# Destination blocks rounded up to four tiles: 148 steps of two half groups in place of 160, in an edge-message and relational graph network

### What does this kernel compute?

```python
# message layers, three times; _mlp is silu(x @ W1 + b1) @ W2 + b2
msg_in = jnp.concatenate([h[src], h[dst], edge_attr], axis=1)
msg = _mlp(msg_in, W1e, b1e, W2e, b2e)
agg = segment_sum(msg, dst) / max(degree, 1)
h = h + _mlp(jnp.concatenate([h, agg], axis=1), W1n, b1n, W2n, b2n)
...
# relational layers, three times, relu behind the first two
seg = edge_type * n_nodes + dst
agg = segment_sum(x[src], seg) / max(count, 1)        # 4 relations x 3125 nodes
x = x @ root + b + einsum('rni,rio->no', agg, W)
...
x = layernorm(x + result)                             # behind each trio
```

### Which lines change?

A destination block is rounded up to four tiles, and the worst case becomes 148 groups of 8 tiles. A group then has two halves of 4 tiles, each with a destination block of its own: it has two destination addresses, its sums are kept apart by half, and the accumulators are added to half by half. In relational passes a step makes two accumulations in PSUM, one for each half, each taken out by its own ScalarE copy; VectorE adds the second part to the first for both halves (128x512), and GpSimd adds the third and then each half to its accumulator. On TensorE the loads of the next group's addresses stand ahead of the message sums, and the operand addresses of the next group are computed behind the sums of this one, except at the end of each loop body of four.

```diff
+HT = 4
-    NG = -(-((E + KEYS * (P - 1)) // P + NB * (GT - 1)) // GT)
+    NG = -(-((E + KEYS * (P - 1)) // P + NB * (HT - 1)) // GT)
...
-            t, at = carve(at, W3)
-            msum.append(t)
+            t, at = carve(at, 2 * W3)
+            msum.append(t.rearrange("p (h w) -> p h w", h=2))
...
@@ GpSimd, message passes: both halves joined, then added one by one @@
-                    pool.tensor_tensor(part[:, 0:HID], part[:, 0:HID], part[:, HID:2 * HID], ALU.add
+                    pool.tensor_tensor(part[:, :, 0:HID], part[:, :, 0:HID], part[:, :, HID:2 * HID], ALU.add
                                        ).then_inc(part_step, 1)
...
-                    at = macc[:, bass.ds(to, HID)]
-                    pool.tensor_tensor(at, at, part[:, 0:HID], ALU.add).then_inc(added, 1)
+                    for h in range(2):
...
+                        at = macc[:, bass.ds(to[h], HID)]
+                        pool.tensor_tensor(at, at, part[:, h, 0:HID], ALU.add
+                                           ).then_inc(part_step if h == 0 else added, 1)
...
@@ GpSimd, relational passes @@
-                        pool.wait_ge(acc_read, done(m))
+                        pool.wait_ge(parts_joined, done(k * NG + g))
...
-                        pool.tensor_tensor(part[:, :, 0:HID], part[:, :, 0:HID], part[:, :, HID:2 * HID], ALU.add
+                        both = part.rearrange("p h r m f -> p (h r) m f")
+                        pool.tensor_tensor(both[:, :, 0, :], both[:, :, 0, :], both[:, :, 2, :], ALU.add
                                            ).then_inc(part_step, 1)
-                        pool.wait_ge(part_step, 2 * m + 1)
-                        pool.tensor_tensor(part[:, :, 0:HID], part[:, :, 0:HID], part[:, :, 2 * HID:K3], ALU.add
-                                           ).then_inc(part_step, 1)
-                        pool.wait_ge(part_step, 2 * m + 2)
-                        pool.tensor_tensor(at, at, part[:, :, 0:HID], ALU.add).then_inc(added, 1)
+                        for h in range(2):
+                            pool.wait_ge(part_step, steps + 1 + h)
+                            at = acc[:, bass.ds(to[h], R * HID)].rearrange("p (r f) -> p r f", r=R)
+                            pool.tensor_tensor(at, at, part[:, h, :, 0, :], ALU.add
+                                               ).then_inc(part_step if h == 0 else added, 1)
...
@@ ScalarE, relational passes: one copy for each half @@
+                def keep_sums(g, u, h, l=l):
+                    if h == 0:
+                        act.wait_ge(added, done(l * NG + g - 2))
+                    act.wait_ge(summed, done(half(l, g, h)))
+                    act.copy(part_sum[u % 2][:, h, :, :, :].rearrange("p r m f -> p r (m f)"),
+                             accp[h].rearrange("p (r w) -> p r w", r=R)[:, :, 0:K3]).then_inc(acc_read, 1)
...
+                    def keep(g, u, sums=2):
+                        if sums > 1:
+                            keep_sums(g - 3, (u + 1) % 4, 1)
+                        keep_gathered(g, u, 0)
+                        if sums > 0:
+                            keep_sums(g - 2, (u + 2) % 4, 0)
+                        keep_gathered(g, u, 1)
...
@@ TensorE @@
+                def rows_of(u, ahead, l=l):
+
+                    off = [pe.snap(r, min_val=0, max_val=SPAN * ROWW * (NS - 1)) for r in tile_regs[u % 2]]
+                    rows = [(table_flat[:, bass.ds(o, K3)], table_next[:, bass.ds(o, K3)]) for o in off]
...
+                    if ahead:
+                        for pair in rows:
+                            for ap in pair:
+                                pe.lower_ap(ap)
...
+                def sum_relation(g, u, j, l=l):
+
+                    h, r = divmod(j, R)
+                    if j == 0:
+                        pe.wait_ge(oh_made, done(g + (l - LAYERS) * NG))
+                        pe.wait_ge(gat_read, done(2 * (l * NG + g) + 1))
+                    if r == 0:
+                        pe.wait_ge(acc_read, done(half(l, g, h) - 2))
+                    for t in range(HT * h, HT * h + HT):
+                        ins = pe.matmul(accp[h][:, 256 * r:256 * r + K3], oh4[u][:, t, r * P:(r + 1) * P],
+                                        gb[u][:, t, :], start=t % HT == 0, stop=t % HT == HT - 1)
+                    if r == R - 1:
                         ins.then_inc(summed, 1)
...
                             turn_dst_hots(g, u)
+                            load_places(g + 1, u + 1)
                         if not known or g >= LAG:
                             sum_messages(g - LAG, (u + 4 - LAG) % 4)
-                        if gathers:
-                            load_places(g + 1, u + 1)
...
+                    return rows_of(u + 1, True) if gathers and not last else None
...
@@ VectorE, relational passes @@
+                def join_parts(g, u, l=l):
+                    dve.wait_ge(acc_read, done(half(l, g, 1)))
+                    part = part_sum[u % 2].rearrange("p h r m f -> p (h r) m f")
+                    dve.tensor_tensor(part[:, :, 0, :], part[:, :, 0, :], part[:, :, 1, :], ALU.add
+                                      ).then_inc(parts_joined, 1)
...
+                    def hots_and_parts(g, u, parts=True):
+                        for h in range(2):
+                            if parts and h == 0:
+                                join_parts(g - 4, u)
+                            type_hots(g, u, h)
```

More of the change, by code:

```diff
@@ L45, in gnn_kernel @@
     QUADS = NG // 4
-    TP = NT // P
+    TP = 2 * -(-NT // (2 * P))
+    NTP = TP * P
     GP = NG // 2
@@ L382, in done, with rel_half, half @@
             return n + 1 + PRE
+        def rel_half(l, g, h):
+            return 2 * ((l - LAYERS) * NG + g) + h
+        def half(l, g, h):
+            return LAYERS * NG + rel_half(l, g, h)
         block = ctx.enter_context(nc.Block())
@@ L554, in add_sums @@
                     part = msum[u % 2]
-                    reg = pool.alloc_register(f"macc_at{l}_{u}_{isinstance(g, int)}")
-                    pool.load([reg], places[0:1, bass.ds(ROW * g + GT + 1, 1)])
-                    to = pool.snap(reg, min_val=0, max_val=REC * (NB - 1))
+                    regs = [pool.alloc_register(f"macc_at{l}_{u}_{h}_{isinstance(g, int)}") for h in range(2)]
+                    pool.load(regs, places[0:1, bass.ds(ROW * g + GT + 2, 2)])
+                    to = [pool.snap(reg, min_val=0, max_val=REC * (NB - 1)) for reg in regs]
                     pool.wait_ge(acc_read, done(n))
@@ L592, in _ @@
                     for u in range(4):
[L593 to L596, removed]
-                        pool.wait_ge(acc_read, done(m))
+                        g = 4 * i + u
+                        m = (LAYERS + k) * NG + g
+                        steps = 3 * LAYERS * NG + 2 * (k * NG + g)
@@ L598, in _ @@
+                        regs = [pool.alloc_register(f"acc_at{k}_{u}_{h}") for h in range(2)]
+                        pool.load(regs, places[0:1, bass.ds(ROW * g + GT + 4, 2)])
+                        to = [pool.snap(reg, min_val=0, max_val=R * HID * (NB - 1)) for reg in regs]
+                        part = part_sum[u % 2]
+                        pool.wait_ge(parts_joined, done(k * NG + g))
                         pool.wait_ge(added, done(m - 1))
-                        at = acc[:, bass.ds(to, R * HID)].rearrange("p (r f) -> p r f", r=R)
@@ L610, in _ @@
+                        for reg in regs:
+                            pool.free_register(reg)
         @block.scalar
@@ L722, in keep_msums, with keep_gathered @@
                     act.wait_ge(summed, done(n))
-                    act.copy(msum[u % 2][:, 0:w], accp[u % 2][:, 0:w]).then_inc(acc_read, 1)
-                def keep_gathered(g, u, l=l):
+                    act.copy(msum[u % 2][:, :, 0:w],
+                             accp[u % 2][:, 0:2 * W3].rearrange("p (h w) -> p h w", h=2)[:, :, 0:w]
+                             ).then_inc(acc_read, 1)
+                def keep_gathered(g, u, h, l=l):
                     n = l * NG + g
[L727 to L739, removed]
+                    if h == 0:
+                        act.wait_ge(summed, done(half(l, g - 4, 1)))
+                    act.wait_ge(gathered, done(2 * n + h))
+                    act.copy(gb[u % 4][:, 4 * h:4 * h + 4, :],
+                             gat[:, 1024 * h:1024 * h + 1024].rearrange("p (j w) -> p j w", j=4)
+                             [:, :, 0:K3]).then_inc(gat_read, 1)
+                def keep_sums(g, u, h, l=l):
+                    if h == 0:
+                        act.wait_ge(added, done(l * NG + g - 2))
+                    act.wait_ge(summed, done(half(l, g, h)))
+                    act.copy(part_sum[u % 2][:, h, :, :, :].rearrange("p r m f -> p r (m f)"),
+                             accp[h].rearrange("p (r w) -> p r w", r=R)[:, :, 0:K3]).then_inc(acc_read, 1)
                 if l < LAYERS:
@@ L756, in _ @@
                 else:
```

(84 more changed lines are left out.)

106 lines of the change are left out of this document (48 added, 58 removed).

### Where does the old version spend its time?

How to read it: one execution, slowest core, us unless ns; L and a number is a source line. 1 busy time by engine, 2 the same in 40 slices (tenths; PEclk the granted TensorE clock), 3 DMA queues, 4 the chain that set the end, 5 groups by cost and what they waited for, 6 DMA issues and landing times.

```text
span 5828.7 us, 173701 instructions
## 1 busy us (share of the span) xinstructions
PE 4717.0 (81%) x47638; PEld 4041.8 (69%) x47639; DVE 3973.2 (68%) x9658; ACT 2768.2 (47%) x4407; POOL 3418.3 (59%) x4499
## 2 busy tenths in 40 slices
PE   2666666660477777888888888899999999999998
PEld 2444444440366665777767777699999999999997
DVE  6444444440599996777767777688866888578885
ACT  1111111102466665777767777455554555455553
POOL 0777777771377774555535555466654666456663
PEclk9999999995799998999999999899998999899997
DMA  8111111117899995777757777244432444234441
GB/s 329 29 29 29 29 29 29 29 28 225 300 343 344 341 344 212 266 264 265 265 174 265 264 264 263 81 132 133 133 112 91 133 133 133 87 113 132 133 133 56
DMA packets 358468, 975.43 MB, mean 167 GB/s; under 512 B 71168, under 2 KB 83796, under 8 KB 358411
## 3 DMA queue, kind: packets, MB, share of 16 engines
q1 hardware_dynamic: 317352, 946.00, 48.8%
q0 software_dynamic: 38400, 28.13, 2.7%
q10 hardware_dynamic: 2658, 0.51, 0.0%
HBM read 774.54 MB, written 199.06 MB: 167 GB/s over the span
## 4 chain that ended last, share of the span: by engine, by line
PE 56%; POOL 22%; issue 10%; DMA 4%; another core or an unknown queue 2%; ACT 2%; DVE 2%; POOLq 2%; SPq 0%; ACTq 0%; DVEq 0%
PE sums L986 21%; POOL recs L526 15%; PE gat L943 11%; PE gat L944 10%; PE gat L947 4%; PE sums L977 4%; POOL arena L546 3%; DMA arena<-recs 3%; PE sums L957 2%; ACT arena L716 2%; POOL arena L549 2%; PE gat L1069 1%; DMA recs<-arena 1%; POOL arena L561 1%
## 5 line engine op out<-in xcount | busy, mean ns | idle before, releaser
L943 PE MATMUL gat<-table,arena 128*128 x7680 | 1905.8, 248 | 346.2 <-DVE arena L1350 167.3
L944 PE MATMUL gat<-table,arena 128*128 x7680 | 1908.9, 249 | 0.0
L986 PE MATMUL sums<-arena 128*128 128x192 bf16 x15360 | 1887.2, 246 | 0.0
L1366 DVE TENSOR_SCALAR arena<-iota_s,meta_t 128x512 bf16<-128x512 int16 x3840 | 1524.5, 470 | 361.7 <-PE sums L986 361.7
L986 PEld LDWEIGHTS sums<-arena 128*128 128x128 bf16 x15360 | 1325.2, 98 | 0.0
L526 POOL DMA_INDIRECT recs<-arena x800 | 952.2, 1190 | 377.5 <-issue 377.5
L730 ACT CAST arena<-gat 128x768 bf16<-128x768 f32 x960 | 767.0, 799 | 809.1 <-PE gat L944 809.1
L943 PEld LDWEIGHTS gat<-table,arena 128*128 128x128 bf16 x7680 | 744.3, 97 | 528.4 <-issue 458.6
L947 PE MATMUL gat<-table,arena 128*128 x3840 | 951.3, 248 | 0.0
L549 POOL TENSOR_TENSOR arena<-arena 128x512 bf16<-128x512 f32 x480 | 522.5, 1089 | 697.0 <-ACT arena L716 696.7
L1350 DVE TENSOR_TENSOR arena<-arena,gat 128x256 f32<-128x256 f32 x1920 | 811.9, 423 | 65.8
(11 more groups left out here) (184 smaller groups left out, 6391.4 us busy)
## 6 DMA issues: line engine op xcount, KB each, us to landing
arena<-hots_d SPq DMA_DIRECT2D x320, 768.0 KB, 4.5
arena<-hots_d SPq DMA_DIRECT2D x480, 512.0 KB, 3.5
arena<-recs SPq DMA_DIRECT2D x640, 272.0 KB, 3.8
hots_d<-arena SPq DMA_DIRECT2D x160, 768.0 KB, 5.1
arena<-rows_d SPq DMA_DIRECT2D x160, 512.0 KB, 6.4
recs<-arena SPq DMA_DIRECT2D x1, 43520.0 KB, 119.8
recs<-arena POOLq DMA_INDIRECT x800, 2.9
arena<-in_edge_attr_dram SPq DMA_DIRECT2D x100, 62.5 KB
```

Of the source, the lines that this page charges most:

```text
L943: pe.matmul(at, ohT[u][:, 0, tile], table_flat[:, bass.ds(off[j], K3)], start=True, stop=False)
L944: ins = pe.matmul(at, ohT[u][:, 1, tile], table_next[:, bass.ds(off[j], K3)], start=False, stop=l >= LAYERS)
L986: ins = pe.matmul(accp[s][:, 256 * r:256 * r + K3], oh4[u][:, t, r * P:(r + 1) * P], gb[u][:, t, :], start=t == 0, stop=t == GT - 1)
L1366: ins = dve.tensor_scalar(oh4[u][:, j, :], iota_s[:], meta_t[:, bass.ds(GT * g + j, 1), PT - HID], None, ALU.is_equal)
```

### How fast was the old version?

| | before |
|---|---|
| measured, median of 3 runs | 5822.28 us (5820.36 to 5826.18) |
| profiled execution, its own time | 5830.41 us |
| span of the profiled execution | 5828.7 us |
| mean granted TensorE clock | 0.959 |
| PE busy | 4717.0 us, 81% |
| PE weight loads busy | 4041.8 us, 69% |
| DVE (VectorE) busy | 3973.2 us, 68% |
| ACT (ScalarE) busy | 2768.2 us, 47% |
| POOL (GpSimd) busy | 3418.3 us, 59% |
| DMA moved | 975.43 MB, mean 167 GB/s |

### What was predicted before the run?

It took DMA to bound the first message pass and PE the relational ones, VectorE about level. Savings of 63 + 101 + 45 + 143 - 45 + 5 = 312 us gave 5510 us, range 5430 to 5620.

### What happened to the run time?

Change in run time: +3.2%.

The changed kernel takes 6011.29 us (median of 4 runs, 5998.84 to 6025.05) against 5822.74 us for the kernel before (4 runs, 5820.36 to 5826.18): 1.0321 times as long, 95% interval 1.0306 to 1.0336. It does the six passes in 148 steps instead of 160 and is 189 us slower.

What follows compares the result with a forecast made beforehand.

Steps and rivals of the forecast that it cites:

- Its step that failed: All six passes: 148 steps instead of 160, each as long as before, with 0.1 us a step added in relational passes.
- 3.2 us for eight one-hots: Relational passes: VectorE's time a step before the change; with 0.71 us for the new add, 3.91 us.
- 98 less: Three relational passes: 143 us saved by fewer steps, less 45 us lost to bunched addresses and VectorE's waits.
- way to the slower side: Bunched addresses stall PE in every pass, VectorE limits relational ones: 0.35 us a step over 740, about 5840 us; slower 0.04.
- GpSimd "fits": Relational passes: GpSimd's add of 1.09 us and two of 0.80 us, 2.7 us and its waits, fit in a step.
- The first message pass: Held by DMA at 5.23 us a step with unchanged traffic per step; 12 steps fewer give 63 us.
- the first term: Later message passes: 4.2 us a step, twelve steps fewer in two passes give 101 us.
- The second term: Later message passes: loading next addresses ahead of the sums may hide a third of PE's idle, 0.15 us a step, 45 us.
- The bunch of addresses in the relational passes: Sixteen addresses computed at the step's end can leave PE a gap; with VectorE's wait 0.1 us a step, 45 us lost.
- Set-up: Before the passes: fewer records are loaded, saving some 5 us.

### Why was the prediction wrong?

It forecast 5510 us, 5.4% faster, and the kernel became 3.2% slower. Its step that failed is that a step of a pass keeps its length, or grows by 0.1 us in the relational passes; in fact the step grew in every pass. The largest part is VectorE in the relational passes, where GpSimd's adds hold up its one-hots.

**The main cause: VectorE became the limit of the relational passes.** The prediction took VectorE's 3.2 us for eight one-hots as a fixed cost, added 0.71 us for the new add, and called 3.91 us level with TensorE's 3.96. The add was sized rightly (0.68 us, of which 0.6 count). But the 3.2 us was no cost of the one-hots: alone each takes 0.34 us, one starts every 0.26 us, and the eight fill some 2.1 us. The rest was time in which GpSimd's adds held them up, one add of three falling in VectorE's idle time. With VectorE's add in, with one of GpSimd's adds twice as wide and no idle time left, nearly every add met a one-hot, the eight took 4.18 us, and the step 4.65 us. The three passes took 171 us more in place of 98 less. With GpSimd's relational adds cut to 4 of 64 columns and everything else left, the passes fell from 688 to 594 us, the one-hots from 590 to 349 ns on average, and the kernel took 5710.52 us, 2% below the kernel before. With VectorE's add cut to 4 columns instead they took 617 us. With both joining adds on GpSimd they took 752 us. So the cost isn't only the moved add but also GpSimd work beside VectorE's one-hots. The prediction did name VectorE as the limit of these passes in its way to the slower side, with a chance of 0.04 for slower, 0.35 us a step in five passes and 5840 us; but it had no price for what GpSimd does to VectorE, and in these passes the step grew by 0.70 us.

**GpSimd "fits".** The prediction summed GpSimd's three adds of a relational step to 2.7 us and its waits, which fits in the step. As a sum of its own time that was fair (1.27 us where 1.09 was taken, and 0.82 twice), but whether it fitted wasn't the question; whom it held up was.

**The first message pass.** The prediction said 5.23 us a step, held by DMA, 63 us saved. The window it read, 1450 to 2080 us, began 71 us ahead of the first gather; the pass itself ran at 4.63 us a step. It went to 5.32 us, 47 us more. With GpSimd adding only one half, the pass fell from 787 to 702 us, while DMA moved the same bytes a step faster (333 against 300 GB/s). So the adds by half, not DMA, are what it lost by, and that rise of GpSimd's work was left out of the forecast. Whether GpSimd's own chain sets the step or its hold on VectorE isn't separated. TensorE's addresses count here too: with their loading put back behind the sums the pass took 830 us, at a lower granted clock.

**The later message passes.** 101 us were forecast for fewer steps and 45 for loading TensorE's addresses ahead of the sums, and 39 came. The step of 4.2 us was the bytes of a step over the mean rate from 2200 to 2700 us, a window that holds the 55 us between two passes; the passes ran at 4.01 us a step, so the first term is 96 us, a small miss. The second term was about right in size: with the loading put back behind the sums, these passes took 647 and 653 us instead of 622, 0.16 to 0.20 us a step where 0.15 was taken. What the forecast missed is the second destination address on TensorE: with the loading put back and only one destination address for both halves, the passes took 593 and 594 us, 4.01 us a step, the step before; with two, 0.36 to 0.40 us more a step. Of this 0.23 us is the load, which takes 1.076 us for 10 registers against 0.844 us for 9, and 0.11 us is a longer stretch of gather products. The early loading won back about half of that.

**The bunch of addresses in the relational passes.** Computing sixteen addresses at the end of a step was charged with 0.1 us a step, together with VectorE's wait. With GpSimd's adds cut to 4 of 64 columns the step was 4.01 us against 3.95, so the bunch costs 0.07 us at most; its share of that wasn't isolated.

**Set-up and the stretches between passes.** 5 us were forecast for set-up, and 26 came. The 42 us lost between and behind the passes, where each pass's last sums are copied out and added before the node work can start, were not forecast. With GpSimd adding one half in the message passes, the stretch from the last gather of the first pass to the first of the second fell from 64.1 to 56.5 us (before: 55.3), and the three stretches behind message passes by 16 us together. With GpSimd's relational adds cut to 4 of 64 columns, the three stretches behind relational passes fell from 245.5 to 222.3 us (before: 221.5). So the drain of the last adds, as GpSimd and VectorE run it, accounts for some 39 of the 42 us.

Summed: 269 us of the miss lie in the relational passes, 110 in the first message pass, 107 in the later two, 42 in the stretches between, and -21 in the set-up.

### What carries over to other kernels?

Fewer steps are worth what they promise only if no engine beside the limit grows per step: list each engine's busy time, not just the limiting one's, at the new step. A mean duration that another engine's work has lengthened isn't a cost to add to; look at the shortest duration of the instruction first, and treat work moved or widened on GpSimd as VectorE work where VectorE does such one-hots. Check that a window from which a step length is read lies wholly inside the pass.

### What did the runs show of the hardware?

- One-hots on VectorE (128x512 bf16 from int16, a comparison with a scalar) took some 342 ns with no GpSimd add beside them, and up to 1408 ns beside a GpSimd add of 1.27 us, ending with it. The rate of long ones, 2.9 a step, is nearly the number of GpSimd's adds, three. With the adds cut to 4 of 64 columns (0.25 to 0.33 us each) no one-hot of the three passes took over 450 ns.
- VectorE's comparison of the edge types in the first message pass (128x32) took 218 ns on average in the kernel before, and 1042 ns in the changed kernel, where it fell beside a GpSimd subtraction of 1.18 us and ended just behind it.
- An address load into registers took on TensorE's queue 0.59 us for 8 registers, 0.844 us for 9 and 1.076 us for 10: the ninth and the tenth cost 0.25 and 0.23 us. The Trainium skill's page "DMA: Bandwidth & Descriptors", section "Latency and other measured facts", gives such a load a floor of about 600 ns; the 8-register loads here agree, and GpSimd's 1-register load with 0.288 us lies below it, where the measurement decides. These are lines of the kernel before, TensorE's load of 8 registers in a relational pass and GpSimd's of one in a message pass:

```profile
L927 PEldq TENSOR_LOAD <-places x51: 587/592/596, 4001.0 to 4199.0; - x51
```

```profile
L556 POOLq TENSOR_LOAD <-places x50: 285/288/311, 2401.5 to 2598.7; - x50
```

- The granted clock of TensorE over the whole span was 0.863 in the profiled run of the changed kernel and 0.959 before. Most of this lies in the set-up: in most of its slices the changed kernel stands at 0.5, the lower level of 1.2 GHz, and its set-up ended 26 us earlier all the same. Two executions of the kernel before with a mean of 0.863 took 5830 and 5831 us. In the windows compared above it is 1.00, but for the first message pass of the changed kernel (0.97).
